# Transposed context split from PSUM into two float32r parts, keys as three float32r passes

## The edit

ScalarE casts the high part straight from PSUM, between the sixth and the seventh probability of its step; VectorE subtracts it from the same PSUM tile for the low part. The full copy zT and its semaphore go. The key weights are split into wkh and wkl once, and each key tile is three float32r passes in place of one float32 matmul. Transposes, keys and scores wait for the low part. GpSimd has no subtraction left.

```diff
@@ -89,7 +89,6 @@
         xmid = sb("xmid", [P, B, P])
         xctx = sb("xctx", [P, GPB, TG, P])
         zt = sb("zt", [P, GPB, TG, P])
-        zT = sb("zT", [P, 2, TG, P])
         zTh = sb("zTh", [P, 2, TG, P], F32R)
         zTl = sb("zTl", [P, 2, TG, P], F32R)
         qwh = sb("qwh", [P, B, H, P], F32R)
@@ -99,6 +98,8 @@
 
         amat = sb("amat", [P, 2, P])
         wproj = sb("wproj", [P, 3, P])
+        wkh = sb("wkh", [P, P], F32R)
+        wkl = sb("wkl", [P, P], F32R)
         wT = sb("wT", [P, 2, 2, P])
         vo = sb("vo", [P, 2, H, P + 1])
         gcol = sb("gcol", [P, 1])
@@ -211,7 +212,8 @@
         s_sum2 = sem("s_batch_2_expert_sums")
         s_slot = sem("s_slot_free_for_pool")
         s_T = sem("s_group_transposed")
-        s_Tc = sem("s_group_transposed_copied")
+        s_wkh = sem("s_key_weights_high_part")
+        s_wkl = sem("s_key_weights_low_part")
         s_P_last = sem("s_last_group_probs_of_tile")
         s_hi = sem("s_group_high_part")
         s_lo = sem("s_group_low_part")
@@ -308,23 +310,12 @@
 
         @block.gpsimd
         def _(pool):
-            def low_part(b, i):
-
-                k = i % 2
-                pool.wait_ge(s_hi, GPB * b + i + 3)
-                flat = "p t d -> p (t d)"
-                for t in (slice(0, TG // 2), slice(TG // 2, TG)):
-                    nc.gpsimd.tensor_tensor(zTl[:, k, t].rearrange(flat), zT[:, k, t].rearrange(flat),
-                                            zTh[:, k, t].rearrange(flat).bitcast(F32), ALU.subtract).then_inc(s_lo, 1)
-
             pool.dma_start(mask8[:], mask.rearrange("b (p t) -> p b t", p=P)).then_inc(s_mask, 16)
             pool.wait_ge(s_w1, 16)
             for a in range(2):
                 nc.gpsimd.tensor_copy(vo[:, a, :, P], ident[:, P - 1:P].to_broadcast([P, H])).then_inc(s_vo, 1)
 
             def step(b, i):
-                if has(b, i, 2) and not (isinstance(b, int) and b < 0):
-                    low_part(b, i)
                 if has(b, i, 4):
                     g4 = GPB * b + i + 4
                     pool.wait_ge(s_mask, 16)
@@ -337,11 +328,7 @@
                                                 nm[:, i % 2, t:t + 1], ALU.mult, ALU.add).then_inc(s_z, 1)
                     nc.gpsimd.tensor_copy(zt[:, i, :, P - 1], mk[:, i % 2, :]).then_inc(s_z, 1)
 
-            step(-1, 0)
-            low_part(-1, 2)
-            step(-1, 1)
-            low_part(-1, 3)
-            for i in range(2, GPB):
+            for i in range(GPB):
                 step(-1, i)
             run_steps(pool, step)
 
@@ -428,15 +415,13 @@
                 act.wait_ge(s_ny, 2 * n - 1)
                 nc.scalar.activation(ny[:, lo:hi], nl[:, lo:hi], ACT.Exp, scale=-0.5).then_inc(s_ny, 1)
 
-            def transposed_copy(b, i):
-
-                act.wait_ge(s_T, GPB * b + i + 4)
-                nc.scalar.copy(zT[:, (i + 1) % 2], pT[:]).then_inc(s_Tc, 1)
-
             def high_part(b, i):
 
-                act.wait_ge(s_Tc, GPB * b + i + 4)
-                nc.scalar.copy(zTh[:, (i + 1) % 2], zT[:, (i + 1) % 2]).then_inc(s_hi, 1)
+                g = GPB * b + i
+                act.wait_ge(s_T, g + 4)
+                if not (isinstance(b, int) and g + 3 < 2):
+                    act.wait_ge(s_S, g + 2)
+                nc.scalar.copy(zTh[:, (i + 1) % 2], pT[:]).then_inc(s_hi, 1)
 
             def batch_sums(b):
                 act.wait_ge(s_PV, GPB * (b + 1) + GPB)
@@ -450,17 +435,19 @@
                 rsqrt_due = has(b, i, 2) or has(b, i, 4)
                 if has(b, i, 1):
 
-                    probabilities(b, i, {5: lambda: group_rsqrt(b, i)} if rsqrt_due else {})
+                    between = {5: lambda: group_rsqrt(b, i)} if rsqrt_due else {}
+                    if has(b, i, 3):
+                        between[6] = lambda: high_part(b, i)
+                    probabilities(b, i, between)
                 elif rsqrt_due:
                     group_rsqrt(b, i)
-                if has(b, i, 3):
-                    high_part(b, i)
                 if has(b, i, 0) and i == GPB - 1:
                     batch_sums(b)
 
 
             rsqrt_guess(qnb[:, 0:B], qnl[:, 0:B], qny[:, 0:B], s_lnin, s_lnout, 1)
             copy(wproj[:], SA[:, 0:3, :], s_pe0, 1, s_wcopy)
+            copy(wkh[:], wproj[:, 2, :], s_wcopy, 1, s_wkh)
             copy(zlT[:], PY, s_lT, 1, s_lTc)
             group_rsqrt(-1, 0)
 
@@ -476,7 +463,6 @@
             act.wait_ge(s_amat, 3)
             nc.scalar.activation(wT[:, 0], SB_[:, 0:2, :], ACT.Copy, scale=gcol[:, 0:1])
             copy(wT[:, 1], SB_[:, 2:4, :], s_pe0, 2, s_wcopy)
-            transposed_copy(-1, 1)
             high_part(-1, 1)
             copy(qT[:], PY, s_qT, 1, s_qTc)
             square(-1, 2)
@@ -487,7 +473,6 @@
             copy(g2[:], K1[:, 0:2, :], s_pe0, 4, s_wcopy)
             rsqrt_guess(nb0[:], nl0[:], ny0[:], s_nb0, s_ny0, 1)
             copy(qw[:, :, 0, :], SC, s_qw, 3, s_qwc)
-            transposed_copy(-1, 2)
             high_part(-1, 2)
 
             act.wait_ge(s_guard, 1)
@@ -582,7 +567,7 @@
                 g = GPB * b + i
                 pe.wait_ge(s_z, (TG + 1) * (g + 4))
                 if not (isinstance(b, int) and g + 3 < 1):
-                    pe.wait_ge(s_Tc, g + 3)
+                    pe.wait_ge(s_lo, g + 3)
                 for t in range(TG):
                     last = nc.tensor.transpose(pT[:, t, :], zt[:, (i + 3) % GPB, t, :], ident)
                 last.then_inc(s_T, 1)
@@ -590,11 +575,14 @@
             def keys(b, i):
 
                 g, k = GPB * b + i, i % 2
-                pe.wait_ge(s_Tc, g + 3)
+                pe.wait_ge(s_lo, g + 3)
                 if not (isinstance(b, int) and g + 2 < 2):
                     pe.wait_ge(s_Ksq, g + 1)
                 for t in range(TG):
-                    last = mm(pK[k][:, t * P:(t + 1) * P], zT[:, k, t, :], wproj[:, 2, :])
+                    out_k = pK[k][:, t * P:(t + 1) * P]
+                    mm(out_k, zTh[:, k, t, :], wkh[:], start=True, stop=False)
+                    mm(out_k, zTh[:, k, t, :], wkl[:], start=False, stop=False)
+                    last = mm(out_k, zTl[:, k, t, :], wkh[:], start=False, stop=True)
                 last.then_inc(s_K, 1)
 
             def scores(b, i):
@@ -602,7 +590,7 @@
                 g, k = GPB * b + i, i % 2
                 if not (isinstance(b, int) and g + 2 < 2):
                     pe.wait_ge(s_P, g + 1)
-                pe.wait_ge(s_hi, g + 3)
+                pe.wait_ge(s_lo, g + 3)
 
                 qh, ql = [q[:].rearrange("p b h n -> p b (h n)")[:, bass.ds(b + (i + 2) // GPB, 1), :]
                           .rearrange("p o n -> p (o n)") for q in (qwh, qwl)]
@@ -616,16 +604,9 @@
 
 
                 out_of = [pS[k][:, 2 * t:2 * t + 2, :].rearrange("p h n -> p (h n)") for t in range(TG)]
-                high(0)
-                high(2)
-                pe.wait_ge(s_lo, 2 * g + 5)
-                low(0)
-                high(1)
-                low(1)
-                pe.wait_ge(s_lo, 2 * g + 6)
-                low(2)
-                high(3)
-                last = low(3)
+                for t in range(TG):
+                    high(t)
+                    last = low(t)
                 last.then_inc(s_S, 1)
 
             am = amat[:].rearrange("p a d -> p (a d)")
@@ -638,6 +619,7 @@
             for b in range(B):
                 last = nc.tensor.transpose(PY[:, b, :], qg[:, b, :], ident)
             last.then_inc(s_qT, 1)
+            pe.wait_ge(s_wkl, 1)
             keys(-1, 2)
 
             pe.wait_ge(s_w2, 16)
@@ -689,7 +671,7 @@
 
             for n in range(2):
                 if n:
-                    pe.wait_ge(s_Tc, 3)
+                    pe.wait_ge(s_lo, 3)
                 pe.wait_ge(s_probl, n + 1)
                 for b in range(2 * n, 2 * n + 2):
                     last = mm([PY, PT][n][:, 2 * (b % 2):2 * (b % 2) + 2, :].rearrange("p h n -> p (h n)"), zl[:, b, :],
@@ -732,7 +714,7 @@
                 if isinstance(b, int) and b == B - 1 and i == GPB - 3:
                     pe.wait_ge(s_Y, B)
                     pe.wait_ge(s_vo, 2)
-                    pe.wait_ge(s_Tc, NG)
+                    pe.wait_ge(s_lo, NG)
                     output(0)
                 if isinstance(b, int) and b == B - 1 and i == GPB - 2:
                     pe.wait_ge(s_Ksq, NG - 1)
@@ -880,6 +862,8 @@
                 last.then_inc(done, 1)
 
             normalise(zl, xin, P - 1, range(B), s_zl)
+            dve.wait_ge(s_wkh, 1)
+            v.tensor_tensor(wkl[:], wproj[:, 2, :], wkh[:].bitcast(F32), ALU.subtract).then_inc(s_wkl, 1)
             dve.wait_ge(s_mask, 16)
             v.tensor_copy(maskf[:], mask8[:]).then_inc(s_maskf, 1)
 
@@ -924,12 +908,13 @@
                     if not lns:
                         ln(key_sums())
                     v.tensor_scalar(nb[:, 0:8], nb[:, 0:8], SSQ_MIN, None, ALU.max).then_inc(s_nb, 1)
```

(11 more changed lines are left out.)

## The program it belongs to

```python
xn = layernorm(x, ln_x_g, ln_x_b)            # context, 4 x 2048 x 128
ln = layernorm(latents, ln_l_g, ln_l_b)      # latents, 4 x 128 x 128
q = ln @ W_q
kv = jnp.concatenate([xn @ W_kv, ln @ W_kv], axis=1)
...
qn = rmsnorm(q, q_gamma) * SCALE
kn = rmsnorm(k, k_gamma)
sim = jnp.einsum('bhid,bhjd->bhij', qn, kn)
sim = jnp.where(full_mask[:, None, None, :], sim, neg)
attn = jax.nn.softmax(sim.astype(jnp.float32), axis=-1)
out = jnp.einsum('bhij,bhjd->bhid', attn, v)
...
return out @ W_out + b_out
```

## Where the time went without the edit

| What | Value |
| --- | --- |
| median of three runs | 143.72 us |
| span of the profiled execution, first to last instruction | 141.2 us |
| PE, DVE, ACT, POOL busy in the span | 88%, 77%, 65%, 43% |
| of 54.75 us of the steady stage (39.62 to 94.37), busy PE / DVE / ACT / POOL | 49.99 / 50.21 / 42.83 / 33.53 us |
| chain that ended last, by engine | DVE 41%, PE 27%, issue 16%, ACT 7% |
| ACT cast zTh from zT (L439), mean of 16 | 618 ns |
| DVE L845 stt, 128x4, at 65.97 us | 0.15 us |
| score matmuls, 256 columns: starts of two in a row | 65.42, 65.54 us |
| granted TensorE clock, mean | 0.985 |

### One profiled run, no edit

One profiled execution on the slowest core, in us unless ns is written; L12 is line 12 of the kernel. 1 busy time (PEld: TensorE's weight loads), 2 busy tenths in 40 slices (PEclk: granted clock), 3 DMA queues, 4 the chain that ended last, 5 costly groups with the idle time before them and its releaser, 6 DMA issues.

```text
span 141.2 us, 2871 instructions
## 1 busy us (share of the span) xinstructions
PE 124.3 (88%) x718; PEld 98.1 (69%) x718; DVE 108.0 (77%) x485; ACT 91.6 (65%) x265; POOL 60.8 (43%) x127
## 2 busy tenths in 40 slices
PE   5949799998998988899989799889699998689981
PEld 2238575686887876797788598778599996455550
DVE  1295787879999999799999799999563468683890
ACT  3024758996686876976966977968897924132290
POOL 3001345452745836747638549449357022000070
PEclk9995999999999999999999999999999999999998
DMA  3970100102102022021021134000000000000002
GB/s 70 303 265 0 45 31 17 62 0 77 63 13 79 3 71 75 2 74 62 13 74 41 33 100 122 0 0 0 0 0 5 2 0 0 0 0 0 7 0 74
DMA packets 5020, 6.30 MB, mean 45 GB/s; under 512 B 385, under 2 KB 2705, under 8 KB 5010
## 3 DMA queue, kind: packets, MB, share of 16 engines
q1 hardware_dynamic: 4832, 5.97, 12.9%
q10 hardware_dynamic: 146, 0.20, 0.8%
q0 software_dynamic: 32, 0.01, 0.0%
HBM read 5.92 MB, written 0.26 MB: 44 GB/s over the span
## 4 chain that ended last, share of the span: by engine, by line
DVE 41%; PE 27%; issue 16%; ACT 7%; DMA 4%; DVEq 1%; POOL 1%; ACTq 0%; POOLq 0%
DVE stt L844 9%; DVE bst L838 7%; PE pY L721 5%; DMA xin<-x 4%; DVE stt L841 3%; ACT prob L415 2%; ACT wex L543 2%; DVE stt L845 2%; PE pT L811 2%; DVE mk L915 2%; PE pS L654 1%; DVE nb L847 1%; DVE masked L947 1%; PE pS L577 1%; DVE zl L878 1%
## 5 line engine op out<-in xcount | busy, mean ns | idle before, releaser
L415 ACT ACTIVATE prob<-pS,guard,nr 128x128 f32<-128x128 f32 x128 | 48.0, 468 | 0.2 <-PE pS L615 0.2
L336 POOL TENSOR_SCALAR zt<-xctx,rs,nm 128x127 f32<-128x127 f32 x64 | 29.2, 466 | 40.2 <-DVE nm L952 32.8
L721 PE MATMUL pY<-prob,zt 128*128 128x256 f32 x128 | 30.8, 383 | 1.5 <-ACT y L443 1.5
L721 PEld LDWEIGHTS pY<-prob,zt 128*128 128x128 f32 x128 | 23.0, 190 | 4.7 <-ACT y L443 1.3
L317 POOL TENSOR_TENSOR zTl<-zT,zTh 128x256 fp32r<-128x256 f32 x32 | 22.7, 729 | 6.5 <-ACT zTh L439 6.5
L597 PE MATMUL pK<-wproj,zT 128*128 128x128 f32 x128 | 18.2, 285 | 4.5 <-DVE zT L932 4.5
L597 PEld LDWEIGHTS pK<-wproj,zT 128*128 128x128 f32 x128 | 15.6, 191 | 7.7 <-DVE zT L932 4.7
L611 PE MATMUL pS<-qwh,zTh 128*128 (+1 forms) x64 | 18.9, 306 | 0.0
L612 PE MATMUL pS<-qwl,zTh 128*128 (+1 forms) x64 | 17.4, 282 | 0.0
L615 PE MATMUL pS<-qwh,zTl 128*128 (+1 forms) x64 | 15.8, 288 | 0.0
L844 DVE SCALAR_TENSOR_TENSOR stt<-bst 128x4 f32<-128x4 f32 x17 | 13.9, 816 | 0.1
(11 more groups left out here) (210 smaller groups left out, 202.1 us busy)
## 6 DMA issues: line engine op xcount, KB each, us to landing
xctx<-ctx SPq DMA_DIRECT2D x16, 256.0 KB, 3.1
wexp<-experts SPq DMA_DIRECT2D x1, 512.0 KB, 5.2
w<-later SPq DMA_DIRECT2D x1, 324.0 KB, 5.5
w<-first SPq DMA_DIRECT2D x1, 259.0 KB, 5.5
xin<-x SPq DMA_DIRECT2D x1, 256.0 KB, 5.3
out<-xmid SPq DMA_DIRECT2D x1, 256.0 KB, 2.3
bc<-bcast ACTq DMA_DIRECT2D x1, 196.0 KB
w1b<-second SPq DMA_DIRECT2D x1, 128.0 KB, 5.6
```

The lines of the kernel that those rows point to most:

```text
L336: nc.gpsimd.tensor_scalar(zt[:, i, t, 0:P - 1], xctx[:, i, t, 0:P - 1], rs[:, i % 2, t:t + 1], nm[:, i % 2, t:t + 1], ALU.mult, ALU.add).t ...
L415: last = nc.scalar.activation(prob[:, k, n // H, (n % H) * P:(n % H + 1) * P], pS[k % 2][:, n, :], ACT.Exp, bias=guard[:, 0:1], scale=nr[: ...
L721: last = mm(pY[:, 0:H * P], zt[:, i, t, :], prob[:, i, t, :], start=(i == 0 and t == 0), stop=(i == GPB - 1 and t == TG - 1))
```

## On the chip

Run time went up by 12.3%.

The changed kernel took 161.1 us (median of four runs, 159.71 to 161.55) against 143.68 us before: ratio 1.123, 95% interval 1.118 to 1.128. It is slower, by more than the forecast 150.5 us and outside its range. The profiled execution spans 159.6 us, against 141.2.

The account below looks back on a forecast made before the run. The prediction took a four-engine loop of 6.0 to 6.1 us to bound the step: 0.55 us longer over some 12 steps, plus a little in the last two, less a little in the prologue, about 7 us added; 150.5 us, range 145 to 158.

Parts of the forecast that it names:

- less a little in the prologue: Prologue: stretched operations shorten there, so a little comes off the about 7 us added; no size of its own.
- a loop of 6.0 to 6.1 us: Steady step: new four-engine chain, 5.7 us together, 6.0 to 6.1 with 12 key instructions in place of 8.
- VectorE's own round at 5.8: Steady step: VectorE's 5.50 us, less 1.2, plus about 1.5 between nb and the subtraction; the loop wins over it.
- 0.55 had been said: Steady step: each step 0.55 us longer, over some 12 steps.
- Key passes: Keys on TensorE: 12 instructions instead of 8, at 0.12 us pitch, so 1.4 to 1.5 us instead of 1.16.
- The rival of slow narrow passes: Keys on TensorE: if narrow float32r passes run slower, time is past 160 us; no chance of its own given.
- The small operation of 1.35 us: VectorE's L844, steady step: long while GpSimd's subtraction runs; removing that takes about 1.2 us off the path to nb.
- 138 us: Rival, steady step: fast key passes and early operands let VectorE's 1.2 us through; faster overall had chance 0.15.
- the bound of 5.0: Steady step, in the 138 us rival: TensorE's own 5.0 us per step becomes the limit.
- the expected gain: Steady step: GpSimd's removal takes about 1.2 us off VectorE's path to nb, but turns into ScalarE waiting time.

## Looking back

### Why the prediction was wrong in size and right in direction

**Outcome and main cause.** The change made the kernel slower, 161.1 us against 143.7. Before it, the keys needed only VectorE's copy of the transposed tile, and the low part for the scores came from GpSimd, which had time to spare. Now keys, scores and the next transposes all wait for a subtraction on VectorE behind a cast on ScalarE, each in the middle of a busy program. In the 13 pipelined steps this closes a loop through four engines, 6.02 us a step against 5.43; with only the cast moved ahead of Ln, Exp and the sixth probability, the step took 5.25 us and the kernel 149.65. In the prologue it leaves TensorE waiting, and its clock then stood at 0.50 for some 12 us. Of the 18.4 us of span, 7.7 are in the steps and 10.7 in the prologue; the tail did not move.

**The step that failed: "less a little in the prologue".** The forecast took the prologue as a place of a small gain, since small operations there would shorten. It lost 10.7 us instead; 143.7 us and the 7.7 of the steps alone would make 151.4. The first two low parts were queued on VectorE behind LayerNorm statistics and sums of squares; TensorE waited 1.70 us before the first keys, and its clock stood at 0.50 from 22 to 34 us. The first square of keys came 3.4 us later than before: the wait, a cast and a split of the key weights ahead of it, and a first input that landed 0.5 us later in this execution are in that. Between the first and the second square 11.07 us became 16.84. That is the low clock: in the kernel before with one wait put in ahead of the first square, an execution whose clock fell took 16.65 us there, with the same instructions. From the second square to the first of the steps 6.33 us became 7.87 at full clock: TensorE waited 1.13 us for the third low part, and the keys have four more passes.

**Moving the low parts up.** With only the first two subtractions moved up in VectorE's program, three of six executions kept a mean clock of 0.989 and took 153.8 to 154.3 us, 7 less than the changed kernel. The other three took 158.2, 158.9 and 162.2 us at 0.926 to 0.957. The same program with its clock high and low (153.9 and 158.9 us) is 5 us apart, and the changed kernel's clock was lower still, 0.933 to 0.946; so most of the 7 us are the clock, and what the shorter waits give by themselves is not shown. Even with the clock up, the steps would begin near 39.3 us, an estimate from the span, against 36.05.

**The clock is not set by one wait.** With filler work in the first idle stretch, the clock stayed up until 30 us and fell at the next wait of 2.04 us; the kernel took 159.7 us. With one wait of 2.05 us put into the kernel before, three of five executions took 144.6 to 145.1 us, only the wait's own cost; two took 149.0 and 151.5, and in the trace of the latter the clock stood at 0.50 from 22 to 34 us. What decides between them stays open. The Trainium skill, page "TensorE: Matmul & The Clock Gate", section "What's actually happening", gives the two states as 1.2 and 2.4 GHz; the stretches at 0.50 and 1.00 agree.

**The steady step: right in its mechanism, with some luck in its size.** The forecast was a loop of 6.0 to 6.1 us through keys, square, five probabilities, Ln and Exp, the sixth probability, cast and subtraction, with VectorE's own round at 5.8 behind it. A plain step is 5.89 us, 0.39 longer than the 5.50 before, where 0.55 had been said. The mean grew by more, 0.59 us times 13, because every fourth step grew by 1.1 to 1.2 us; the forecast did not have these apart. With one key pass in three left out the step was 5.71 us, in a single execution, and its chain ran through VectorE's round.

**Key passes: right.** They were priced at 0.12 us; each takes 0.11. Keys start to square grew from 1.25 to 1.59 us. The rival of slow narrow passes did not come about: the kernel is past 160 us, but for another reason.

**GpSimd and VectorE: right in kind, worth more than was said.** The small operation of 1.35 us was charged to GpSimd's subtraction, and 138 us was named as what could be had if that gain came through, with TensorE bounding the step at 5.0 us. With the subtraction alone left out of the kernel before (its result set to zero once), the operation took 0.16 us, the step 4.60 and the kernel 132.0 us, so the bound of 5.0 was too high. The Trainium skill, page "SBUF — State Buffer", section "Who interferes with whom", says that a VectorE instruction with two SBUF inputs contends with a GpSimd instruction that reads SBUF. This case agrees: the stretched operation reads two SBUF operands, while the reduction ahead of it, with one input, took its 0.69 us with or without GpSimd's subtraction.

**Where the expected gain went.** Leaving out GpSimd's subtraction was worth 11.6 us in the kernel before, where it frees VectorE and also lets scores and copy go without waiting. The change got VectorE free (0.16 us for the same operation), and turned it into waiting: per step VectorE sat idle 1.5 us for the cast and ScalarE 1.7 us for the keys. Even with the cast well placed TensorE bounds the step at 5.25 us, against 4.60 with the subtraction alone left out; its four more key passes take about 0.4 of that difference of 0.65.

### What to carry to other kernels

When work moves to an engine that is already in a pipeline, write down the new chain across one whole step, through every engine's program order, before counting what each engine is relieved of: a producer that sits behind unrelated work sets the step. Do the same for the prologue, by itself, where waits are exposed and TensorE, once it had waited, ran at half its clock for some 12 us here. And an operation that takes many times what its like takes is worth more than its own length: see what another engine does at that moment.

### What the runs showed of the hardware

- A 128x4 VectorE operation with two SBUF inputs was held for 1.35 us, to the end of both of GpSimd's back-to-back subtractions (64.60 to 66.02), and not only of the first. Where it came just as the first subtraction ended (at 59.80 us), it took 0.15 us, and the operation behind it was held for the second, 0.75 us.
- Float32r passes of 128 columns follow each other in 0.11 us, those of 256 columns in 0.12, at clock 1.00: the narrow pass is hardly cheaper, and no dearer.
- The same program, with the low parts moved up, ran at a mean clock of 0.989 in 153.9 us and at 0.957 in 158.9 us. Idle stretches of 1.66 to 2.05 us on TensorE came near the falls from 1.00 between 19 and 31 us; with 2.05 us, three of five executions lost no more than the wait.
- The kernel before, with one wait added, took 16.65 us for a stretch of its prologue, with the clock at 0.50 for 12 of them; at clock 1.00 the same 57 matmul records took 11.07 us.
